# A preactivated 3x3 convolution block on eight cores: third set of weight forms and the filters ahead of the first piece, and new orders on VectorE, ScalarE and TensorE

## The diff under test

The third `form_weights` and `filters`, and `end_filters`, move ahead of the first piece and of `sums(1)`. Piece (0, 1) goes ahead of `mean(1)`, `mean(2)` ahead of piece (0, 3), the forms of image 0 are taken in the order 0, 1, 2. The first stretch of `warm` has 56 matmuls for 36, the second 6 for 12. On VectorE and ScalarE the same calls stand in new orders from image 0 to image 3. One pair of stores changes places. No operation is added or dropped but the 14 warm matmuls.

```diff
-            warm(36)
+            warm(56)
             pe.wait_ge(average_ok, 3)
             pe.wait_ge(part_ok, 1)
             group_average(ps[:, 7, 3:4], partial[:, 0:1], pivot_done)
-            warm(12)
+            warm(6)
...
             form_weights(0)
             form_weights(1)
+            form_weights(2)
             direct(0, 0)
+            direct(0, 1)
             mean(1)
-            direct(0, 1)
-            form_weights(2)
             direct(0, 2)
+            mean(2)
             direct(0, 3)
-            mean(2)
             mean_square(1)
+            forms(0, 0)
             forms(0, 1)
             forms(0, 2)
-            forms(0, 0)
             direct(1, 0)
...
             forms(1, 1)
+            mean(3)
             direct(1, 3)
-            mean(3)
```

ScalarE, from its first piece (the order of images 1 to 3 changes in the same manner):

```diff
             filters(0)
             filters(1)
+            filters(2)
+            end_filters()
+            edge_head(0, BOTTOM)
             sums(1)
             affine(0, 0)
+            sums(2)
+            form_head(0, 0)
+            affine(0, 1)
             centres(1)
-            edge_head(0, BOTTOM)
             form_head(0, 2)
-            sums(2)
-            affine(0, 1)
+            squares(1)
             form_head(0, 1)
-            squares(1)
-            filters(2)
-            form_head(0, 0)
+            variance(1)
             centres(2)
-            variance(1)
             affine(0, 2)
-            end_filters()
             group_shift(1)
```

VectorE, images 0 and 1:

```diff
             centre_bottom()
+            lower(0)
+            rest_bottom()
+            form_one(0)
             forms_ends(0)
             add_direct(0, 0)
+            form_two(0)
+            take_steps(dve, 1)
             form_three(0)
-            rest_bottom()
+            form_rest(0, 0)
+            add_direct(0, 1)
             form_four(0)
-            lower(0)
-            take_steps(dve, 1)
-            form_one(0)
-            add_direct(0, 1)
-            form_two(0)
+            form_rest(0, 2)
+            lower(1)
+            take_steps(dve, 2)
+            form_one(1)
             form_rest(0, 1)
-            lower(1)
-            form_rest(0, 2)
+            form_two(1)
+            add_direct(0, 2)
+            lower(2)
+            add_direct(0, 3)
             form_three(1)
-            take_steps(dve, 2)
-            form_rest(0, 0)
-            add_direct(0, 2)
-            form_one(1)
-            form_four(1)
-            add_direct(0, 3)
-            form_two(1)
-            forms_ends(1)
             subtract_head(dve, 1, TOP)
...
```

More of the change, by code:

```diff
@@ L363, in _ @@
             store_edge(2, TOP)
+            store_set(1)
             store_edge(2, BOTTOM)
-            store_set(1)
             store_set(2)
@@ L569, in _ @@
             normalise(1, TOP)
+            evict(0)
+            form_head(1, 0)
             edge_head(1, BOTTOM)
-            form_head(1, 0)
-            evict(0)
+            normalise(1, BOTTOM)
             squares(2)
-            normalise(1, BOTTOM)
             affine(1, 0)
@@ L585, in _ @@
             evict(1)
+            centres(3)
             normalise(2, BOTTOM)
-            form_head(2, 0)
-            centres(3)
+            form_head(2, 1)
             affine(1, 3)
             edge_head(2, BOTTOM)
-            form_head(2, 1)
+            form_head(2, 0)
             affine(2, 0)
+            squares(3)
+            bend(0)
             form_head(2, 2)
-            bend(0)
-            squares(3)
             affine(2, 1)
@@ L600, in _ @@
             variance(3)
+            form_head(3, 0)
             form_head(3, 1)
-            form_head(3, 0)
+            affine(2, 3)
             group_shift(3)
+            edge_head(3, TOP)
+            normalise(3, TOP)
+            edge_head(3, BOTTOM)
+            normalise(3, BOTTOM)
             form_head(3, 2)
[L605 to L608, removed]
+            evict(3)
             bend(2)
-            evict(3)
-            normalise(3, BOTTOM)
             affine(3, 0)
@@ L881, in _ @@
             centre_bottom()
+            lower(0)
+            rest_bottom()
+            form_one(0)
             forms_ends(0)
             add_direct(0, 0)
+            form_two(0)
+            take_steps(dve, 1)
             form_three(0)
-            rest_bottom()
+            form_rest(0, 0)
+            add_direct(0, 1)
             form_four(0)
-            lower(0)
-            take_steps(dve, 1)
-            form_one(0)
-            add_direct(0, 1)
-            form_two(0)
+            form_rest(0, 2)
+            lower(1)
+            take_steps(dve, 2)
+            form_one(1)
             form_rest(0, 1)
-            lower(1)
-            form_rest(0, 2)
+            form_two(1)
+            add_direct(0, 2)
+            lower(2)
+            add_direct(0, 3)
             form_three(1)
-            take_steps(dve, 2)
-            form_rest(0, 0)
-            add_direct(0, 2)
-            form_one(1)
-            form_four(1)
-            add_direct(0, 3)
-            form_two(1)
-            forms_ends(1)
             subtract_head(dve, 1, TOP)
-            lower(2)
+            odd(0)
             form_rest(1, 0)
-            odd(0)
-            form_one(2)
             share_second(0)
@@ L911, in _ @@
             share_last(0)
+            share_first(0)
             share_third(0)
-            share_first(0)
+            form_four(1)
+            forms_ends(1)
             add_direct(1, 0)
             join(0)
+            add_direct(1, 1)
             form_rest(1, 1)
-            add_direct(1, 1)
+            form_one(2)
             form_three(2)
@@ L923, in _ @@
             add_direct(1, 2)
-            forms_ends(2)
+            lower(3)
             subtract_head(dve, 2, TOP)
             odd(1)
-            lower(3)
-            form_rest(2, 0)
[L929 to L936, removed]
+            forms_ends(2)
+            share_last(1)
+            even(1)
+            add_direct(1, 3)
+            share_first(1)
+            share_third(1)
+            share_second(1)
+            add_direct(2, 0)
+            form_rest(2, 0)
             join(1)
+            form_one(3)
             form_rest(2, 1)
@@ L940, in _ @@
             add_direct(2, 1)
+            form_two(3)
             form_three(3)
-            form_one(3)
+            form_rest(2, 2)
+            odd(2)
             form_four(3)
[L944 to L947, removed]
             share_second(2)
             even(2)
+            share_last(2)
+            share_third(2)
+            share_first(2)
+            form_rest(3, 0)
+            form_rest(3, 1)
             add_direct(2, 2)
[L951 to L954, removed]
             join(2)
+            forms_ends(3)
+            subtract_head(dve, 3, TOP)
+            add_set(dve, 1)
             form_rest(3, 2)
-            subtract_head(dve, 3, TOP)
+            odd(3)
             add_direct(2, 3)
-            add_set(dve, 1)
-            add_set(dve, 2)
[L961 to L967, removed]
+            share_second(3)
+            even(3)
+            add_direct(3, 0)
+            share_third(3)
+            share_last(3)
+            share_first(3)
+            add_set(dve, 2)
             join(3)
```

## The computation

```python
def _gn(v, G=32, eps=1e-05):                # group norm, no affine
    ...
    return ((g - m) / jnp.sqrt(s + eps)).reshape(v.shape)

def _L0_conv_ref(x, w, gamma, beta, mean, var):
    fact = gamma * jax.lax.rsqrt(var + EPS)
    ws = w * fact[:, None, None, None]
    delta = jnp.max(jnp.abs(ws), axis=(1, 2, 3), keepdims=True) / QMAX
    wq = _quant_ste(ws, delta)              # 8-bit steps of delta
    y = conv_general_dilated(x, wq, (1, 1), padding=[(1, 1), (1, 1)], ...)
    ...
    y = y + bias_q[None, :, None, None]
    return jnp.where(y >= 0, y, SLOPE * y)

x = x + _L0_conv_ref(_gn(x), ...)           # x: 32 x 128 x 56 x 56, f32
```

## The kernel as it stood

| what | before |
| --- | --- |
| times of the runs, us | 111.1, 100.8, 101.46; median 101.46 |
| profiled execution: its time / span of the slowest core, us | 100.15 / 98.6 |
| PE busy | 84.8 us (86%) |
| VectorE (DVE) busy | 84.0 us (85%) |
| ScalarE (ACT) busy | 70.9 us (72%) |
| chain that ended last, by engine | PE 71%, DMA 15%, ACT 5% |
| form_rest (L732), mean of 12 | 1025 ns |
| add_direct (L805), mean of 17 | 533 ns |
| form_head (L483), mean of 12 | 943 ns |
| sums (L425), mean of 3 | 2810 ns |

### One profiled run, no edit

The page is one execution under the profiler, slowest core; times in us unless marked ns, Lnnn a source line. Parts: engine busy times, 40 slices in busy tenths (PEclk is TensorE's granted clock), DMA queues, the critical chain, the costliest instruction groups (busy, mean ns, idle before and its releaser), DMA issues.

```text
span 98.6 us, 1998 instructions; the slowest of 8 cores (97.3 to 98.6 us)
## 1 busy us (share of the span) xinstructions
PE 84.8 (86%) x554; PEld 53.2 (54%) x554; DVE 84.0 (85%) x153; ACT 70.9 (72%) x93; POOL 20.7 (21%) x33
## 2 busy tenths in 40 slices
PE   0039299769999979999999999999999999999960
PEld 0039298336555635555655655555565555555860
DVE  3347995898999999999997799999899999995730
ACT  2364650699999999999957999997339999207430
POOL 5986194000000320006062006000020000700000
PEclk9999957999999999999999999999999999999998
DMA  1989999999304003000040000302900006930466
GB/s 10 254 194 313 312 301 305 329 363 341 136 0 163 0 0 160 9 0 3 0 163 0 0 7 15 148 3 114 374 0 7 7 0 252 407 155 0 169 275 214
DMA packets 3467, 13.57 MB, mean 138 GB/s; under 512 B 384, under 2 KB 1024, under 8 KB 3072
## 3 DMA queue, kind: packets, MB, share of 16 engines
q1 hardware_dynamic: 3456, 13.44, 39.8%
HBM read 7.01 MB, written 6.42 MB: 136 GB/s over the span
## 4 chain that ended last, share of the span: by engine, by line
PE 71%; DMA 15%; ACT 5%; SPq 3%; issue 2%; DVE 0%; ACTq 0%; DVEq 0%
PE ps L1068 47%; PE ps L1097 23%; DMA xt<-in_x 15%; ACT unused L425 3%; SPq L337 2%; PE ps L979 1%; ACT ps L491 1%; ACT wF L544 1%; SPq L333 1%; PE ps L993 1%; DVE xt L805 0%; ACT small L431 0%; ACT gvar L446 0%; ACT centre L433 0%; ACT centre L432 0%
## 5 line engine op out<-in xcount | busy, mean ns | idle before, releaser
L1068 PE MATMUL ps<-head,wT 128*128 128x392 f16 (+2 forms) x153 | 45.2, 321 | 0.7 <-DVE head L663 0.6
L1068 PE MATMUL ps<-rest,wT 128*128 128x392 f16 (+2 forms) x153 | 45.1, 321 | 0.0
L1097 PE MATMUL ps<-fhead,wF 128*128 128x392 f16 x72 | 23.8, 331 | 0.8 <-ACT wF L544 0.7
L1097 PE MATMUL ps<-frest,wF 128*128 128x392 f16 x72 | 23.8, 331 | 0.0
L1068 PEld LDWEIGHTS ps<-head,wT 128*128 128x128 f16 x153 | 14.9, 98 | 10.8 <-issue 1.8
L1068 PEld LDWEIGHTS ps<-rest,wT 128*128 128x128 f16 x153 | 14.9, 97 | 9.3
L491 ACT ACTIVATE ps<-ps,ybias,yscale 128x392 f32<-128x392 f32 (+2 forms) x17 | 10.6, 626 | 10.0 <-PE ps L1068 9.8
L984 PE MATMUL ps<-ident 128*128 128x128 f16 x70 | 6.8, 281 | 6.5 <-ACT ws L512 6.5
L732 DVE SCALAR_TENSOR_TENSOR frest<-form,scale,fhead 128x784 f16<-128x784 f32 x12 | 12.2, 1025 | 0.0
L483 ACT ACTIVATE fhead<-form,scale 128x784 f16<-128x784 f32 x12 | 11.2, 943 | 1.2 <-POOL scale L403 1.2
L403 POOL TENSOR_TENSOR scale<-gvar,power 128x1 f32<-128x1 f32 x4 | 4.7, 1170 | 32.9 <-ACT gvar L446 31.6
(11 more groups left out here) (101 smaller groups left out, 104.0 us busy)
## 6 DMA issues: line engine op xcount, KB each, us to landing
xt<-in_x SPq DMA_DIRECT2D x3, 1568.0 KB, 17.7
out<-xt SPq DMA_DIRECT2D x4, 784.0 KB, 3.4
out<-xt SPq DMA_DIRECT2D x7, 392.0 KB, 2.4
xt<-in_x SPq DMA_DIRECT2D x3, 392.0 KB, 7.6
xt<-in_x SPq DMA_DIRECT2D x2, 196.0 KB, 7.2
packed<-in_weights SPq DMA_DIRECT2D x1, 290.0 KB, 3.0
packed<-in_weights SPq DMA_DIRECT2D x1, 288.0 KB, 5.0
out<-xt SPq DMA_DIRECT2D x1, 196.0 KB, 3.5
```

Source lines behind the costliest of these rows:

```text
L1068: ins = pe.matmul(piece_psum(i, k), wT[:, tap, :], part[:, b, at + dy:at + dy + hi - lo, dx:dx + W], start=(n == 0), stop=(n == len(order) ...
L1097: ins = pe.matmul(to, wF[:, dx, slot, :], part[:, i % RING, slot_rows(slot), dx:dx + W], start=(dx == 0 and part is fhead), stop=(dx == 2 ...
```

## On the chip

The kernel now needs 2.4% more time.

The changed kernel takes 103.49 us in the median (103.2 to 103.84), the kernel before took 101.29 us in the same comparison: a ratio of 1.0235, 95% interval 1.0174 to 1.0296. All ratios here compare fast runs alone, without the kernel before's 111.1 us, so they differ a little from the quotients of the medians. The loss is clear of the noise; that it is over 2% is not, as the interval begins at 1.0174.

A forecast was written before the change was run, and what follows sets the result against it. TensorE was taken to bound the kernel. Of about 2.1 us removed, about 0.4 us stay after new waits; a quicker average may add 0.1 to 0.2: 0.5 us in sum, so 100.9 us, between 99.8 and 102.2.

The forecast's parts named there:

- By the same count every head, rest and add arrives 0.3 us or more before it is needed: After piece (1, 0): VectorE runs close behind TensorE, yet all its results come at least 0.3 us early, so no waits.
- TensorE sets the end: Whole kernel: TensorE works almost without a gap from 18.2 us to the tail, so only its idle time and order matter.
- About 0.4 us of the 2.1 are left when piece (1, 0) starts: Image 0 to piece (1, 0): about 2.1 us of TensorE waits and moved work saved, new waits leave about 0.4 us.
- The two holes: Image 0: TensorE idles 0.8 us before piece (0, 2) and 0.7 us before piece (0, 3), awaiting delayed VectorE adds.
- A quicker group average may add 0.1 to 0.2 us: Before the first piece: the longer warm stretch fills idle TensorE time at clock 0.82, perhaps gaining 0.1 to 0.2 us.
- The rival: Lower clock or late VectorE loses 2 to 3 us, giving 103.8 us; slower by over 2% had chance 0.07.
- VectorE falling behind in images 2 and 3: Images 2 and 3: the VectorE order falls behind, losing 2 to 3 us, to 103.8 us; over 2% slower: 0.07.
- The clock: TensorE's two new idle times lower the clock as at 0.82, losing 2 to 3 us; over 2% slower: 0.07.

## Review

### Why the prediction was wrong

It said 100.9 us, 99.8 to 102.2, with little change likeliest. 103.49 us were measured, outside the range, and the ratio of 1.0235 (1.0174 to 1.0296) is a loss of 1.7 to 3.0%; to one of over 2% the prediction had given 7 chances in 100.

**The main cause: the new order of VectorE and ScalarE in image 3.** With the old order put back from behind `form_four(3)` and `affine(2, 2)` alone, the kernel took 1.0083 of the kernel before instead of 1.0235, 1.5 of the 2.4 us. With the old front as well it took 1.0005 (0.9962 to 1.0047). The rest of the loss is thus in the front, as far as the intervals tell: put back alone, the old front had given only 0.24%. The new order in the middle costs nothing that was measured. Which of the moves within image 3 cost how much of the 1.5 us, the times do not separate.

**"By the same count every head, rest and add arrives 0.3 us or more before it is needed": this step failed.** No count of it stands in the prediction, and it did not hold: TensorE waited 0.44 and 0.31 us for two form rests, and 0.48 us for a rest of image 2. Before, it had no such wait there. The wait in image 2 was gone with the old front put back. In image 3 two things were missed.

First, TensorE takes forms (3, 1) ahead of forms (3, 0), and the new VectorE order makes the rest of (3, 0) first. VectorE also stood idle for 0.55 us there, waiting for the head of (3, 0). Both rests were done at 77.50 us, and TensorE waited, on core 2:

```profile
75.52 1.98 DVE L732 SCALAR_TENSOR_TENSOR frest<-form,scale,fhead 128x784 f16<-128x784 f32 x2 [0.55 <-ACT fhead L483]
...
77.97 0.33 PE L1097 MATMUL ps<-fhead,wF 128*128 128x392 f16 x1 [0.44 <-DVE frest L732]
...
85.50 0.33 PE L1097 MATMUL ps<-fhead,wF 128*128 128x392 f16 x1 [0.31 <-issue]
```

The last line is the first matmul of forms (3, 2), and "issue" means that the profile shows nothing that it waited for; it starts 0.46 us behind the end of its form rest, as the one above does (0.47), and belongs to the next point.

Second, the last form rest was put at the 1.0 us of the others and took 2.50. In the new order the normalisation that releases GpSimd's subtraction comes earlier, and that subtraction, started at 81.49 us during VectorE's add of set 1 (80.84 to 82.63), ran until 84.20 us. The rest behind that add on VectorE started at 82.54 and ended 0.84 us after the subtraction. With the normalisation moved behind the eviction the rest took 1.03 us and the subtraction 1.73 instead of 2.71, and TensorE's wait before forms (3, 2) was gone; the time was 1.0195 of the kernel before (1.0150 to 1.0239), a gain of 0.4% that the intervals do not confirm. The Trainium skill, page "SBUF — State Buffer", section "Who interferes with whom", says of VectorE instructions with two SBUF inputs that they contend with GpSimd instructions that read SBUF, and "Issue order, not op shape, decides who blocks". The trace agrees: of add, subtraction and rest, started in this order, the add kept its 1.79 us and each of the other two lost time to the one before it, 0.98 and 1.47 us.

**"TensorE sets the end": not in the changed kernel, whose end hangs on the last large store.** In the last 10 us TensorE is not alone: the branch of image 3 must be joined, bent and added, and its 784 KB stored, ahead of the last three small stores. Before, the bend of set 3 on ScalarE started right behind `affine(3, 1)`, so TensorE paced it. After, it waited 1.00 us for VectorE's join. Before, then after, on core 2:

```profile
88.59 0.65 ACT L491 ACTIVATE ps<-ps,ybias,yscale 128x392 f32<-128x392 f32 x1 [4.43 <-PE ps L1068]
89.17 1.68 ACT L506 ACTIVATE branch<-branch,ybias,fscale 128x1568 f32<-128x1568 f32 x1
```
```profile
90.84 0.65 ACT L491 ACTIVATE ps<-ps,ybias,yscale 128x392 f32<-128x392 f32 x1 [4.91 <-PE ps L1068]
92.50 1.69 ACT L506 ACTIVATE branch<-branch,ybias,fscale 128x1568 f32<-128x1568 f32 x1 [1.00 <-DVE branch L795]
```

From `odd(2)` to the join of image 3, VectorE took 18.38 us before and 20.76 after. The held form rest is 1.47 us of the difference, the wait for the head of (3, 0) 0.55, and `form_four(3)`, which stood ahead of `odd(2)` in the old order, 0.48. The add of set 2 stands ahead of the join in both orders and does not explain it. The add of set 3 started at 94.07 us on average of the cores, before at 91.05. That is 3.02 us, with the span 3.04 us longer, though TensorE ended only 1.92 us later. The 3.02 us split by the means of the cores into 0.71 us of a later first piece (which shifts by up to 0.8 us between executions of the same front), 1.21 us of more time from it to TensorE's end, and 1.10 us by which the add moved against that end. The three later waits of TensorE, 0.48, 0.44 and 0.31, come to 1.23 us; as 0.29 us had been gained by piece (1, 0), some 0.3 us of its later end stay unexplained. With the old order of image 3 put back alone, the add stood 3.50 us ahead of TensorE's end again, as before, for 2.41 in the changed kernel. That the span hangs on this add is read from the traces: in eight kernels the end came 7.0 to 7.8 us behind its start, and on core 2 the DMA engines were idle just before the store of set 3 (share 0.00 from 96 to 97 us) and busy from it almost to the end (0.95, 1.02, 0.92). No run moved the store alone.

**"About 0.4 us of the 2.1 are left when piece (1, 0) starts": about right, by terms that were not.** The two holes for the adds of pieces (0, 0) and (0, 1) opened. They were put at 0.8 and 0.7 us and measured 1.50 and 0.56 on core 2. The first add ended 7.46 us behind the start of the first piece, as counted (7.5); but TensorE came to the mean 6.04 us behind it instead of 6.4, and it took 0.36 us more from the add's end to the first matmul, a step not counted. From the first piece to piece (1, 0) the mean of the cores is 21.51 us before and 21.23 after, 0.29 us of gain. On core 1, whose waits the prediction had read, it is 0.50 us, and on core 2, which had other waits before, 0.14. With the holes, 2.06 us together, some 2.6 us must have gone on core 1 and not 2.1; that the two errors cancel is luck.

**"A quicker group average may add 0.1 to 0.2 us": wrong in sign in the traces.** On core 2 the 56 warm matmuls ran from 6.92 to 12.42 us, and the average of the first statistics had to wait for them, though its input was ready at 11.21:

```profile
6.92 5.50 PE L984 MATMUL ps<-ident 128*128 128x128 f16 x56 [6.92 <-ACT ws L512]
12.25 0.33 PE L979 MATMUL ps<-partial,average 128*128 128x1 f32 x2
```

VectorE's pivot behind it waited 1.06 us, and the four last statistics with it. With 36 and 12 again, the first piece started at 17.72 instead of 18.33 us in the trace, but the time was 1.0262 of the kernel before (1.0195 to 1.0328). The price of the warm stretch in the measured time thus stays open.

**The rival.** The strongest way to the other side had two halves. VectorE falling behind in images 2 and 3, at 2 to 3 us and 103.8 us, is in the main what happened, with 1.5 us of it shown for image 3. The clock was not: it was granted in full in every stretch from 10 to 80 us of the slowest core, and one core alone, core 3, showed less (0.77 and 0.80 from 14 to 22 us). The low clock that the prediction started from, 0.82 from 10 to 14 us, stood on one of the eight cores before. A VectorE order said in the same text to have "hardly any slack" should have had far more than 7 chances in 100.

### What to carry to other kernels

When two or more engines run fixed orders, a new order must be laid beside the order of the engine that consumes it, block by block; here the new order of image 3 cost 1.5 us, more than the 0.3 us that the change had gained by piece (1, 0). Ask at the end of the kernel what the last large store waits for, since work off TensorE's path for 80 us can be the path of the last ten. A filler of idle time in front of a needed small matmul must end before its input is ready, or it delays what it should shelter: here the input was ready at 11.21 us and the small matmul started at 12.25. And a wait read on one core should be looked up on the others: here half of them did not have it.

### What the runs showed of the hardware

A form rest on VectorE of 1.03 us took 2.50 us, and a GpSimd subtraction of 1.73 us took 2.71, when they and a VectorE add with both inputs in SBUF overlapped: the add started at 80.84 us, the subtraction at 81.49, the rest at 82.54. Moving one ScalarE call took both back. GpSimd's power on 128x1 may be of the same kind: it took 0.55 us at 73.70 us, and 2.64 us where VectorE took the steps of image 3 beside it (50.46 to 52.24 us). That the steps held it is not shown, as no run moved them:

```profile
50.01 2.64 POOL L403 TENSOR_TENSOR scale<-gvar,power 128x1 f32<-128x1 f32 x1 [6.28 <-ACT gvar L446]
...
73.70 0.55 POOL L403 TENSOR_TENSOR scale<-gvar,power 128x1 f32<-128x1 f32 x1 [11.92 <-ACT gvar L446]
```

The granted clock did not fall in or after TensorE's idle times of 1.50, 0.56 and 0.48 us on core 2: the stretches 20 to 30, 30 to 40 and 50 to 60 us read 1.00.
